# A mixture-of-experts loop adds each tile's rows to the output in two scatters of half the columns

## The chip, the cores and the metric

The program runs on one core of a Trainium2 chip. The metric is the device time of one execution in microseconds (us). Engines are called TensorE (PE in the profile, its weight loads PEld), VectorE (DVE), ScalarE (ACT), GpSimd (POOL) and SyncE (SP). A "q" behind an engine's name in a row marks an instruction of its queue: a register load, a wait, a branch or the issue of a DMA.

## What is computed

One decoder layer on x of 4 x 512 tokens with 512 columns: x + attention (16 heads, causal, quantised linear layers), then + a state space block over a second input, then + a mixture of experts. The change touches only the last part:

```python
probs = softmax(norm(x) @ router_w.T)          # 2048 tokens, 8 experts
scores, idx = top_k(probs, 2)
w = scores / sum(scores)
y = (silu(xn @ w_gate[e].T) * (xn @ w_up[e].T)) @ w_down[e].T    # 512 -> 352 -> 512
out = x + sum over a token's two experts of w * y
```

## The kernel before

The first three quarters of the time go to the front, the attention and the state space block, and to joining them (up to about 980 us). Then VectorE works out the routing: each of the 4096 pairs of token and expert gets a slot, slots of one expert lie together, and 128 slots make a tile. There are 39 tiles (`TILES`), each for one expert (`tile_e`). Slots that no token fills point to a row that no token of the tile has. GpSimd copies each token's row (512 columns, and five of bookkeeping: the token's number, whether the slot is empty, the second expert, two weights) into the DRAM tensor `slots_x` by 32 indirect DMAs, plain scatters (line 620). They wait for `r_slots`, which VectorE gives at line 1600. Meanwhile ScalarE and VectorE split the expert weights into two fp16 parts each (`split_weights`, `high_part`).

Then comes the expert loop, two tiles a turn, each engine with its own instruction order, tied by semaphores:

- SyncE loads tile j's rows from `slots_x` into `e_x[j % 2]` (line 511), once the tile's buffer was transposed (`e_tr`) and its indices read (`id_done`).
- TensorE, in the turn for tile j: two value loads of the expert numbers into registers (`expert`, line 1202), the transposes of tile j+1 (`rows_t`, line 1209), the transposes of the activations of tile j-1 (line 1229), gate and up products of tile j (lines 1221, 1222), the down product of tile j-1 (line 1239). All stand in one queue, in this order.
- ScalarE turns the transposed rows and activations into fp16 (lines 911, 916) and computes silu (line 921).
- VectorE computes the low fp16 parts (lines 1629, 1654), the weights and the output row of each slot (`row_ids`, lines 1634 to 1642, the last one writes `ids`), the product of gate and up (line 1649), and last `rows_out` (line 1660): the down product times the slot's weight into `e_y[j % 2]`. That waits for `y_home`, which tells that the tile before the last one, which used the same buffer, has left it.
- GpSimd adds tile j's rows to `out` in DRAM (`rows_home`, lines 624 to 630) by an indirect DMA with addition: 128 rows of 2 KB, one for each slot, at the rows in `ids`. A token appears in two tiles, possibly in two that follow each other, and an addition reads and rewrites its row, so GpSimd waits for the landing (`d_ey`) before it goes on, and only then tells `y_home`.

`out` was filled with x before (line 499). At the end SyncE waits for the last two landings (line 517), and every engine drains its queue.

Of the kernel before, what the change touches and what calls it, by code (L numbers as in the profile page):

```python
# [19 lines left out]
P = 128  # L20
NB, S, E = 4, 512, 512
KT = E // P
TOK = NB * S
TT = TOK // P
# [15 lines left out]

TILES = (2 * TOK) // P + NE - 1
LAST = TILES - 1
EW = E + 5
TOKEN, EMPTY, SECOND, WEIGHT = range(E, E + 4)
EPS = 1e-5
ROUND = 1.5 * 2.0**23
KB = 1024
# [4 lines left out]
ALU = mybir.AluOpType  # L52
ACT = mybir.ActivationFunctionType
AX = mybir.AxisListType.X
F32 = mybir.dt.float32
BF16 = mybir.dt.bfloat16
I32 = mybir.dt.int32
# [60 lines left out]
def decoder_layer(nc, x, ctx_t, w_attn_t, in_w_t, ssm_par, xp_t, dt_w_t, router_t, wg_t, wu_t, wd_t,  # L118
                  k_square, k_sel, k_shift, k_head, k_route, out):
    x_tok = x.rearrange("b (t p) c -> b p t c", p=P)  # L120
    with ExitStack() as ctx:
        base = (nc.sbuf_base + 63) // 64 * 64

        def at(name, offset, shape, dt):
            return nc.alloc_sbuf_tensor_at(name, shape, dt, offset=base + int(offset))
# [11 lines left out]
        def take(name, shape, dt, size):  # L137
            nonlocal o
            t = at(name, o, shape, dt)
            o += size  # L140
            return t
# [6 lines left out]
        h = take("h", [P, NH, S], F32, NH * 2 * KB)  # L148
# [34 lines left out]
        zeros = at("zeros", 131.75 * KB, [P, EW], F32)  # L183
# [44 lines left out]
        pad_p = take("pad_p", [P, 1], F32, 32)  # L228
# [13 lines left out]
        e_x = at("e_x", 136 * KB, [P, 2, EW], F32)  # L242
# [7 lines left out]
        e_aT = at("e_aT", 199 * KB, [P, 2, 2, FK, P], F16)  # L250
        e_y = at("e_y", 202 * KB, [P, 2, E], F32)
        j_n4 = at("j_n4", 198 * KB + 768, [P, 4, EW], F32)
        ids = at("ids", 207 * KB + 128, [P, TILES], I32)
        tile_f = at("tile_f", 207 * KB + 320, [P, TILES], F32)

        ro = 186 * KB + 256
# [4 lines left out]
        z16 = take("z16", [P, TT], F32, 64)  # L261
# [10 lines left out]
        sx = take("sx", [P, TT, NE], F32, 512)  # L272
        slf = take("slf", [P, 2, TT], F32, 128)
        tef = take("tef", [P, TILES], F32, 192)
        meta = take("meta", [P, TT, EW - E], F32, 320)
        w_tile = take("w_tile", [P, TILES], F32, 192)
        w_part = take("w_part", [P, 2, 2], F32, 32)
        iota_p = take("iota_p", [P, P], F32, 512)
# [3 lines left out]
        empty_t = take("empty_t", [P, TILES], F32, 192)  # L282
# [7 lines left out]
        tile_no = c_route[:, 2 * TT * NE:].rearrange("p (j e) -> p j e", e=NE)  # L290
# [17 lines left out]
        consts, zeroed = sem("consts"), sem("zeroed")  # L308
        wabs_done, wsum_done, wt_done = sem("wabs_done"), sem("wsum_done"), sem("wt_done")
        dve_steps, act_steps, pool_steps = sem("dve_steps"), sem("act_steps"), sem("pool_steps")  # L310
        dve_own, act_own, pool_own = sem("dve_own"), sem("act_own"), sem("pool_own")
# [34 lines left out]
        d_ey = [sem("d_ey0"), sem("d_ey1")]  # L346
# [6 lines left out]
        id_done, y_home = sem("id_done"), sem("y_home")  # L353
# [20 lines left out]
        def _(sp):  # L374
# [139 lines left out]
            sp.dma_start(e_x[:, 0], slots_xt[LAST]).then_inc(d_ex[0], 16)  # L514

            for c in range(2):
                sp.wait_ge(d_ey[c], 16 * ((TILES + 1 - c) // 2))


        @block.gpsimd  # L520
        def _(pool):
            own = Chain(pool, pool_own)
# [94 lines left out]
            for t in range(TT):  # L617
                pool.wait_ge(r_norm, t + 1)
                for j in range(2):
                    pool.indirect_dma_start(  # L620
                        out=slots_x, out_offset=bass.IndirectOffsetOnAxis(ap=slot[:, j, t:t + 1], axis=0),
                        in_=j_n4[:, t % 4], in_offset=None).then_inc(sc_done[t % 4], 16)

            def rows_home(j):
                pool.wait_ge(id_done, j + 3)
                pool.wait_ge(e_dev, j + 3)
                pool.indirect_dma_start(out=out, out_offset=bass.IndirectOffsetOnAxis(ap=ids[:, j:j + 1], axis=0),  # L627
                                        in_=e_y[:, j % 2], in_offset=None, compute_op=ALU.add).then_inc(d_ey[j % 2], 16)
                pool.wait_ge(d_ey[j % 2], 16 * (j // 2 + 1))
                pool.sem_inc(y_home, 1)  # L630

            pool.sem_inc(y_home, 2)
            for b in range(NB):
# [632 lines left out]
        def _(dve):  # L1266
# [8 lines left out]
            own.link(v.tensor_reduce(clip[:, 0:1], c_sq[:, 3], AX, ALU.add))  # L1275
            own.link(v.tensor_scalar(pad_p[:], clip[:, 0:1], -1.0, P - 1.0, ALU.mult, ALU.add))
            own.link(v.memset(zeros[:, E:EW], 0.0))
            v.memset(zeros[:, EMPTY:EMPTY + 1], 1.0).then_inc(zeroed, 1)
            v.tensor_copy(identF[:], c_sq[:, 0])
            v.tensor_copy(identB[:], c_sq[:, 0])  # L1280
            v.tensor_copy(maskQ[:], c_sq[:, 1])
# [314 lines left out]
            own.link(v.tensor_scalar(tile_f[:], tef[:], float(NE - 1), None, ALU.min))  # L1596
            own.mark(v.tensor_copy(meta[:, :, SECOND - E], ixf[:, 1]))
            own.mark(v.memset(meta[:, :, EMPTY - E], 0.0))
            own.link(v.tensor_scalar(meta[:, :, 0], tile_no[:, 0:TT, 0], float(P), pad_p[:, 0:1], ALU.mult, ALU.add))
            v.tensor_copy(tile_e[:], tile_f[:]).then_inc(r_slots, 1)  # L1600

            per_e = incl[:, :, TT - 1]
# [15 lines left out]
            own.link(v.tensor_copy(empty_e[:, 0:NE], bank[7][:, 0:NE]))  # L1618
            own.link(v.tensor_tensor(of_e[:], of_e[:], empty_e[:, None, :].broadcast_to([P, TILES, NE + 1]), ALU.mult))
            own.link(v.tensor_reduce(empty_t[:], of_e[:], AX, ALU.add))  # L1620
            split_weights(3)
            for c in range(4, CHUNKS):
                split_weights(c)
# [7 lines left out]
            def row_ids(j, c):  # L1631
                second, e = e_x[:, c, SECOND:SECOND + 1], tile_f[:, bass.ds(j, 1)]
                apart(dve, dve_steps)
                own.mark(v.scalar_tensor_tensor(out=w_part[:, c, 0:1], in0=second, scalar=e, in1=e_x[:, c, WEIGHT:WEIGHT + 1],
                                                op0=ALU.not_equal, op1=ALU.mult))
                own.mark(v.scalar_tensor_tensor(out=w_part[:, c, 1:2], in0=second, scalar=e, in1=e_x[:, c, WEIGHT + 1:EW],
                                                op0=ALU.is_equal, op1=ALU.mult))
                dve.wait_ge(dve_own, own.at + own.n)
                apart(dve, dve_steps)
                own.mark(v.tensor_tensor(w_tile[:, bass.ds(j, 1)], w_part[:, c, 0:1], w_part[:, c, 1:2], ALU.add))  # L1640
                apart(dve, dve_steps)
                v.scalar_tensor_tensor(out=ids[:, bass.ds(j, 1)], in0=e_x[:, c, EMPTY:EMPTY + 1],
                                       scalar=empty_t[:, bass.ds(j, 1)], in1=e_x[:, c, TOKEN:TOKEN + 1],
                                       op0=ALU.mult, op1=ALU.add).then_inc(id_done, 1)

            def act(j, c):
                dve.wait_ge(e_silu, j + 1)
# [88 lines left out]
```

## Time and profile before

| | us |
|---|---|
| median of 3 runs (lowest to highest) | 1327.57 (1326.19 to 1329.67) |
| the profiled execution | 1330.75 |
| its span, first to last instruction | 1328.9 |
| busy: TensorE / VectorE / GpSimd / ScalarE | 1011.2 / 923.7 / 709.0 / 632.9 |
| expert loop, first scatter's start to last one's | 1072.4 to 1318.1 |

The granted clock of TensorE is a share of full speed (1.00 is 2.4 GHz, 0.50 is 1.2 GHz). A row of busy times by windows gives the stretch, its length, the busy us of PE, PEld, DVE, ACT and POOL with the number of instructions, the granted clock, the mean busy share of the 16 DMA engines and what they moved in GB/s. A row of the timeline gives start, duration, engine, line, operation, what is written from what, a count, and in brackets the idle time of the engine ahead of it and what ended that. Matmuls overlap, so a merged row of several ends a little after the next may start; starts are what is compared here. An indirect DMA's row on GpSimd is the issue, not the flow of its bytes; its landing is told apart.

### The profile page before, as it was taken

To read this page: it belongs to the slowest core of one execution; us is meant where nothing else is said; L and a number is where in the kernel's file an instruction comes from. 1 tells how busy PE (TensorE), PEld (TensorE's weight loads), DVE (VectorE), ACT (ScalarE), POOL (GpSimd) and SP (SyncE) were. 2 spreads that over 40 slices of the span, in tenths; PEclk is the share of its full clock that TensorE was granted. 3 is DMA by queue.
4 is the path that set the end of the run, shared out by engine and by line. 5 is a ranking of instruction groups with operands and counts; after the bars stand their busy time and mean duration, and the time that the engine had idled before them with its cause. 6 is when DMAs were issued, how large, how long until landed. Compare 5 with 4: busy or idle time off the path is not lost.

```text
span 1328.9 us, 24961 instructions
## 1 busy us (share of the span) xinstructions
PE 1011.2 (76%) x5667; PEld 611.6 (46%) x5721; DVE 923.7 (70%) x1688; ACT 632.9 (48%) x1131; POOL 709.0 (53%) x561
## 2 busy tenths in 40 slices
PE   3585789878997888889878888845630299999995
PEld 1232345545554555455545554544430156666662
DVE  4996877897778778977897788577767444444442
ACT  3556455556565555565555555434338422222221
POOL 0003777797879778977797788300007412222221
PEclk9777799999999999999999989876655599999998
DMA  9930677678776877687668776454173334444443
GB/s 341 280 96 29 210 242 237 197 217 250 237 206 205 245 227 217 213 249 228 200 217 247 226 215 203 169 185 164 51 267 150 136 69 80 81 79 79 79 80 40
DMA packets 139641, 237.36 MB, mean 179 GB/s; under 512 B 15088, under 2 KB 40176, under 8 KB 139616
## 3 DMA queue, kind: packets, MB, share of 16 engines
q1 hardware_dynamic: 131440, 218.38, 54.0%
q0 software_dynamic: 8176, 18.70, 7.1%
q8 instruction: 9, 0.15, 0.0%
q14 instruction: 16, 0.13, 0.0%
HBM read 195.16 MB, written 41.86 MB: 178 GB/s over the span
## 4 chain that ended last, share of the span: by engine, by line
PE 32%; POOL 16%; issue 16%; DVE 13%; DMA 13%; SPq 5%; ACT 3%; DVEq 1%; POOLq 1%; ACTq 0%
POOL hC L573 7%; PE bank L1239 6%; PE bank L1221 5%; PE bank L1222 5%; DMA Bs<-bc_rows 4%; DMA Cs<-bc_rows 4%; SPq L432 3%; DMA k_parts<-parts_b 3%; PE bank L1018 3%; DVE h L1395 2%; POOL slots_x L620 2%; POOL dBu L566 2%; DVE mx L1414 2%; PE bank L1209 2%; PE bank L1061 2%
## 5 line engine op out<-in xcount | busy, mean ns | idle before, releaser
L573 POOL TENSOR_TENSOR hC<-h,Cs 128x512 f32<-128x512 f32 x256 | 333.2, 1318 | 9.0 <-PE bank L1018 3.8
L1395 DVE TENSOR_TENSOR_SCAN h<-bank,dBu 128x512 f32<-128x512 f32 x256 | 307.3, 1209 | 6.7 <-ACT bank L769 6.3
L1018 PE MATMUL bank<-hC,identF 128*128 128x512 f32 x512 | 288.5, 652 | 8.4 <-ACT uy L757 7.9
L769 ACT ACTIVATE bank<-delta,negA 128x512 f32 (+1 forms) x256 | 175.8, 687 | 223.8 <-DVE h L1395 223.4
L566 POOL TENSOR_TENSOR dBu<-du,Bs 128x512 f32<-128x512 f32 x128 | 163.3, 1276 | 111.6 <-DMA Bs<-bc_rows 102.8
L627 POOL DMA_INDIRECT out<-e_y,ids x39 | 60.8, 1559 | 210.0 <-DMA out<-e_y,ids 132.1
L1061 PEld LDWEIGHTS bank<-vf,pT 128*128 128x128 f32 x1280 | 166.8, 191 | 1.7 <-issue 0.5
L1061 PE MATMUL bank<-vf,pT 128*128 128x33 f32 x1280 | 165.1, 265 | 0.9
L818 ACT ACTIVATE pT<-bank,cqk 128x512 f32<-128x512 f32 (+3 forms) x256 | 131.0, 524 | 68.4 <-PE bank L1049 47.3
L1377 DVE TENSOR_TENSOR dBu<-bank,Bs 128x512 f32<-128x512 f32 x128 | 86.6, 676 | 97.4 <-DMA Bs<-bc_rows 97.3
L1221 PE MATMUL bank<-wg,e_xT 128*128 x468 | 141.3, 315 | 0.0
L1222 PE MATMUL bank<-wu,e_xT 128*128 x468 | 141.2, 315 | 0.0
L1033 PE MATMUL bank<-k_st,q_st 128*128 (+4 forms) x256 | 70.9, 314 | 81.3 <-DVE mx L1414 68.7
L1414 DVE TENSOR_REDUCE mx<-bank 128x1 f32<-128x128 f32 (+3 forms) x256 | 112.5, 478 | 16.8 <-PE bank L1035 16.5
L1018 PEld LDWEIGHTS bank<-hC,identF 128*128 128x128 f32 x512 | 83.6, 199 | 29.6 <-issue 17.0
L1046 PE MATMUL bank<-q_st,k_st 128*128 (+4 forms) x256 | 77.2, 301 | 18.2 <-ACT pT L818 9.5
L1033 PEld LDWEIGHTS bank<-k_st,q_st 128*128 (+1 forms) x256 | 26.3, 103 | 136.5 <-issue 122.3
L1239 PE MATMUL bank<-wd,e_aT 128*128 (+1 forms) x351 | 82.2, 379 | 1.3 <-DVE e_aT L1654 1.3
L1209 PE MATMUL bank<-identF,e_x 128*128 128x128 f32 x156 | 25.7, 288 | 63.9 <-DMA e_x<-slots_x 59.0
L921 ACT ACTIVATE e_s<-bank 128x352 f32<-128x352 f32 x39 | 18.1, 464 | 115.1 <-PE bank L1222 115.1
L1649 DVE SCALAR_TENSOR_TENSOR e_a<-bank,e_s 128x352 f32<-128x352 f32 x39 | 20.5, 525 | 70.3 <-ACT e_s L921 70.3
L911 ACT ACTIVATE e_xT<-bank 128x512 f16<-128x512 f32 x39 | 23.3, 597 | 90.2 <-PE bank L1209 90.2
(243 smaller groups left out, 1790.5 us busy)
## 6 DMA issues: line engine op xcount, KB each, us to landing
Bs<-bc_rows SPq DMA_DIRECT2D x256, 256.0 KB, 4.3
Cs<-bc_rows SPq DMA_DIRECT2D x256, 256.0 KB, 4.1
slots_x<-zeros SPq DMA_DIRECT2D x1, 10081.5 KB, 50.6
e_x<-slots_x SPq DMA_DIRECT2D x39, 258.5 KB, 3.6
q_st<-q_parts SPq DMA_DIRECT2D x64, 128.0 KB, 3.2
k_st<-k_parts SPq DMA_DIRECT2D x64, 128.0 KB, 4.7
wg<-in_wg_t SPq DMA_DIRECT2D x8, 704.0 KB, 8.8
wu<-in_wu_t SPq DMA_DIRECT2D x8, 704.0 KB, 9.3
```

Of the source, the lines that this page charges most:

```text
L566: nc.gpsimd.tensor_tensor(dBu[:, n % NDB], du[:, c], Bs[n % NBB][:], ALU.mult).then_inc(dBu_pool, 1)
L573: nc.gpsimd.tensor_tensor(hC[:, n % NHC], h[:, n % NH], Cs[n % NCC][:], ALU.mult).then_inc(hC_done, 1)
L769: nc.scalar.activation(ps_dA[(n + 2) % NDA][:], delta[:, nx % 2], ACT.Exp, scale=negA[:, nx % NG, (n + 2) % NST:(n + 2) % NST + 1]).then_i ...
L818: nc.scalar.activation(pT[:, i % NPT, 0:w], ps_sc[i % 2][:, 0:w], ACT.Exp, scale=cqk[:, 0:1]).then_inc(exp_done, 1)
L1018: mm(ps_y[:], identF[:], hC[:, n % NHC], start=n == 0, stop=n == NST - 1, skip_group_check=True).then_inc(y_acc, 1)
L1033: mm(ps_max[m % 2][:, 0:w], q_st[:, it % 2, hh, qt * P:(qt + 1) * P], k_st[:, it % 2, hh, 0:w], start=True, stop=False, skip_group_check=True)
L1061: last = mm(ps_o[hh % 2][:, qt * (HD + 1):(qt + 1) * (HD + 1)], pT[:, i % NPT, (qt - kt) * P:(qt - kt + 1) * P], vf[:, kt, hh], start=kt = ...
L1221: mm(bank[1 + c][:, 0:FI], xs, wg16[:, e, part, k], start=first, stop=final)
L1222: last = mm(bank[3 + c][:, 0:FI], xs, wu16[:, e, part, k], start=first, stop=final)
L1239: last = mm(bank[6 + c][:], a, wd16[0:w, e, part, f], start=f == 0 and n_term == 0, stop=f == FK - 1 and n_term == 2)
L1395: v.tensor_tensor_scan(h[:, n % NH], ps_dA[n % NDA][:], dBu[:, n % NDB], 0.0, ALU.mult, ALU.add).then_inc(scan_done, 1)
L1414: v.tensor_reduce(mx[:, qt, hh:hh + 1], ps_max[m % 2][:, 0:(qt + 1) * P], AX, ALU.max).then_inc(max_done, 1)
```

## The change

`rows_home` issues two scatters for each tile, each with 256 of the 512 columns. `out` is viewed as 4096 half rows; token t's halves are 2t and 2t+1. The first half waits for the landing of the first half of the tile in front, the second for that of the second half, and `y_home` for tile j-1 is told between the two issues of tile j. `d_ey` counts by halves instead of by buffers. To have the indices, the row of a slot carries two token entries (2t and 2t+1) instead of one, so it is 518 columns wide instead of 517; the number that empty slots are given is doubled; `row_ids` writes two indices for each tile.

```diff
-EW = E + 5
-TOKEN, EMPTY, SECOND, WEIGHT = range(E, E + 4)
+EW = E + 6
+TOKEN, EMPTY, SECOND, WEIGHT = E, E + 2, E + 3, E + 4
+EH = E // 2
...
-        ids = at("ids", 207 * KB + 128, [P, TILES], I32)
+        ids = at("ids", 206 * KB + 896, [P, 2, TILES], I32)
...
             for c in range(2):
-                sp.wait_ge(d_ey[c], 16 * ((TILES + 1 - c) // 2))
+                sp.wait_ge(d_ey[c], 16 * TILES)
...
+            out_h = out.rearrange("t (h c) -> (t h) c", h=2)
+
             def rows_home(j):
                 pool.wait_ge(id_done, j + 3)
                 pool.wait_ge(e_dev, j + 3)
-                pool.indirect_dma_start(out=out, out_offset=bass.IndirectOffsetOnAxis(ap=ids[:, j:j + 1], axis=0),
-                                        in_=e_y[:, j % 2], in_offset=None, compute_op=ALU.add).then_inc(d_ey[j % 2], 16)
-                pool.wait_ge(d_ey[j % 2], 16 * (j // 2 + 1))
-                pool.sem_inc(y_home, 1)
+                for half in range(2):
+                    if j:
+                        pool.wait_ge(d_ey[half], 16 * j)
+                    if j and half:
+                        pool.sem_inc(y_home, 1)
+                    pool.indirect_dma_start(out=out_h, out_offset=bass.IndirectOffsetOnAxis(ap=ids[:, half, j:j + 1], axis=0),
+                                            in_=e_y[:, j % 2, half * EH:(half + 1) * EH], in_offset=None,
+                                            compute_op=ALU.add).then_inc(d_ey[half], 16)
...
-            own.link(v.tensor_scalar(meta[:, :, 0], tile_no[:, 0:TT, 0], float(P), pad_p[:, 0:1], ALU.mult, ALU.add))
+            own.link(v.tensor_scalar(z16[:], tile_no[:, 0:TT, 0], float(P), pad_p[:, 0:1], ALU.mult, ALU.add))
+            for half in range(2):
+                own.mark(v.tensor_scalar(meta[:, :, half], z16[:], 2.0, float(half), ALU.mult, ALU.add))
+            dve.wait_ge(dve_own, own.at)
             v.tensor_copy(tile_e[:], tile_f[:]).then_inc(r_slots, 1)
...
             own.link(v.tensor_reduce(empty_t[:], of_e[:], AX, ALU.add))
+            own.link(v.tensor_scalar(empty_t[:], empty_t[:], 2.0, None, ALU.mult))
...
-                v.scalar_tensor_tensor(out=ids[:, bass.ds(j, 1)], in0=e_x[:, c, EMPTY:EMPTY + 1],
-                                       scalar=empty_t[:, bass.ds(j, 1)], in1=e_x[:, c, TOKEN:TOKEN + 1],
-                                       op0=ALU.mult, op1=ALU.add).then_inc(id_done, 1)
+                for half in range(2):
+                    ins = v.scalar_tensor_tensor(out=ids[:, half, bass.ds(j, 1)], in0=e_x[:, c, EMPTY:EMPTY + 1],
+                                                 scalar=empty_t[:, bass.ds(j, 1)],
+                                                 in1=e_x[:, c, TOKEN + half:TOKEN + half + 1], op0=ALU.mult, op1=ALU.add)
+                ins.then_inc(id_done, 1)
```

## Rows read from the trace of the kernel before

**Rows 1.** Busy by windows in the loop: stretch, length, engines' busy us, clock, DMA.

```profile
1100.00:1140.00 40.00, 39.58 (x249) 24.45 (x248) 18.58 (x49) 8.65 (x18) 9.49 (x7) 1.00 0.46 80
...
1260.00:1300.00 40.00, 39.29 (x249) 24.49 (x247) 19.11 (x50) 9.45 (x20) 9.42 (x7) 1.00 0.42 73
```

**Rows 2.** The chain that ended last, its end: start, us, what.

```profile
1311.96 5.26 DMA out<-e_y,ids
1318.06 1.56 POOL out L627
```

**Rows 3.** Timeline of GpSimd in the loop, the first scatter and two later ones.

```profile
1072.41 1.61 POOL L627 DMA_INDIRECT out<-e_y,ids  x1 [23.54 <-DVE e_y L1660]
...
1098.60 1.56 POOL L627 DMA_INDIRECT out<-e_y,ids  x1 [5.16 <-DVE e_y L1660]
1105.28 1.55 POOL L627 DMA_INDIRECT out<-e_y,ids  x1 [5.13 <-DMA out<-e_y,ids]
```

**Rows 4.** Timeline of TensorE, down products (L1239) and transposes (L1209) of some tiles.

```profile
1094.83 2.11 PE L1239 MATMUL bank<-wd,e_aT 128*128 x9
...
1101.12 2.11 PE L1239 MATMUL bank<-wd,e_aT 128*128 x9
...
1103.18 0.65 PE L1209 MATMUL bank<-identF,e_x 128*128 128x128 f32 x4
...
1107.58 2.11 PE L1239 MATMUL bank<-wd,e_aT 128*128 x9
...
1109.64 0.65 PE L1209 MATMUL bank<-identF,e_x 128*128 128x128 f32 x4
```

**Rows 5.** Waits from 1060 us on: who for what, us in total, times, longest.

```profile
POOL out L627 <- DMA out<-e_y,ids: 132.1, 27, 5.1
...
DVE e_y L1660 <- POOLq L630: 1.9, 2, 0.9
```

**Rows 6.** Value loads by line, four windows: ns min/median/max, first and last start.

```profile
L1202 PEldq TENSOR_LOAD <-tile_e x4: 296/308/324, 1060.4 to 1068.4; - x4
...
L1202 PEldq TENSOR_LOAD <-tile_e x2: 296/363/430, 1101.4 to 1102.3; - x2
...
L1202 PEldq TENSOR_LOAD <-tile_e x2: 309/653/997, 1107.5 to 1108.9; - x2
...
L1202 PEldq TENSOR_LOAD <-tile_e x3: 297/299/313, 1300.1 to 1306.5; - x3
```

**Rows 7.** Windows behind the scatter of 1105.28; last two columns: DMA share, GB/s.

```profile
1107.20:1107.80 0.60, 0.60 (x6) 0.33 (x5) 0.00 (x0) 0.00 (x0) 0.00 (x0) 1.00 1.03 62
1107.80:1108.40 0.60, 0.60 (x4) 0.29 (x3) 0.05 (x1) 0.46 (x1) 0.00 (x0) 1.00 0.24 14
1108.40:1109.00 0.60, 0.60 (x4) 0.29 (x3) 0.47 (x1) 0.00 (x0) 0.00 (x0) 1.00 0.70 227
1109.00:1110.60 1.60, 1.60 (x12) 1.01 (x10) 0.75 (x1) 0.27 (x1) 0.00 (x0) 1.00 1.04 216
```

**Rows 8.** Timeline of GpSimd ahead of the loop, one plain scatter of many alike.

```profile
1004.47 1.43 POOL L620 DMA_INDIRECT slots_x<-j_n,slot  x1 [0.30 <-issue]
```

**Rows 9.** Timeline of VectorE: two routing operations, then the index and what follows it.

```profile
992.09 0.22 DVE L1599 TENSOR_SCALAR meta<-c_route,pad_p 128x16 f32<-128x16 f32 x1
...
992.35 0.18 DVE L1600 CAST tile_e<-tile_f 128x39 int32<-128x39 f32 x1
...
1105.97 0.22 DVE L1642 SCALAR_TENSOR_TENSOR ids<-e_x,empty_t 128x1 f32 x1
1106.11 0.55 DVE L1654 TENSOR_TENSOR e_aT<-bank,e_aT 128x384 f16<-128x384 f32 x1
```

**Rows 10.** The end: last e_y, scatters' landing after their start, GpSimd's drain.

```profile
1314.15 0.75 DVE L1660 TENSOR_SCALAR e_y<-bank,w_tile 128x512 f32<-128x512 f32 x1 [2.30 <-PE bank L1239]
...
DMA to landing us min/median/max: 4.6/5.6/5.8
...
L121 POOLq DRAIN  x1: 5866/5866/5866, 1322.8 to 1322.8; - x1
```

More of the change, by code:

```diff
@@ L274, in decoder_layer @@
         tef = take("tef", [P, TILES], F32, 192)
-        meta = take("meta", [P, TT, EW - E], F32, 320)
+        meta = take("meta", [P, TT, EW - E], F32, 384)
         w_tile = take("w_tile", [P, TILES], F32, 192)
@@ L1277, in _ @@
             own.link(v.memset(zeros[:, E:EW], 0.0))
-            v.memset(zeros[:, EMPTY:EMPTY + 1], 1.0).then_inc(zeroed, 1)
+            v.memset(zeros[:, TOKEN + 1:EMPTY + 1], 1.0).then_inc(zeroed, 1)
             v.tensor_copy(identF[:], c_sq[:, 0])
```

## The prediction

> **What bounds the kernel now.** Everything the change does per tile lies in the last fifth of the span, the expert loop over 39 tiles, so I read that stretch only. First the busy times by windows [rows 1]: TensorE is busy for 39.3 to 39.6 of every 40 us at full granted clock, the other engines for less than half. That looks like a plain TensorE bound, with nothing for a scatter to give back. The chain that ended last says the same up to the last tile and then names the scatter [rows 2]: scatter 37 starts at 1311.96, scatter 38 can't start before 1318.06.
>
> The timeline of the scatters and of TensorE shows more [rows 3, 4]. From the scatter of tile 0 (1072.41) to that of tile 37 (1311.96) there are 37 periods, 239.55 us, so 6.474 us a tile. TensorE's shortest period is 6.29 (1094.83 to 1101.12). So 0.18 us a tile is lost, 6.8 us in all. The waits of GpSimd [rows 5] show who is near this period: 27 of 39 scatters started when the scatter in front had landed. A scatter takes 1.56 us on GpSimd and 5.1 us more until the next may start [rows 3], 6.66 together; this chain gets some slack back only when a tile on TensorE is late.
>
> How does a late scatter delay TensorE? Not through the buffers: VectorE waits for them twice in the whole loop, 1.9 us [rows 5]. It is the two value loads (line 1202) by which TensorE's queue reads the expert numbers ahead of the next transposes [rows 6]. Four loads ahead of the first scatter took 296 to 324 ns. Of the two loads of a tile in the loop, the second takes about 0.30, the first 0.43 to 1.0, and its end stands at a fixed distance from the scatter: 1101.4 + 0.43 is 3.23 us after the scatter at 1098.60 and 1107.5 + 1.00 is 3.2 after that at 1105.28. The first of these loads began 2.8 us behind its scatter, the second 2.2: the start varies, the end doesn't. Two tiles stand here for the 34 or so in the loop. Two loads that began 0.2 and 0.4 us after their scatters (1299.92 and 1306.10) took 0.30 [rows 6]. The windows of DMA traffic show the same stretch from the other side [rows 7]: from 1.9 to 3.1 us after a scatter's start the DMA engines move 14 to 62 GB/s, and 227 right after. So each scatter holds these loads until about 3.25 us after its start.
>
> That closes a path over two tiles, of four distances between rows [rows 3, 4, 6]: TensorE's down product to scatter, without waiting for a landing, 3.77 (1094.83 to 1098.60); scatter to the end of the held load 3.25; that to the transposes 1.25 (mean of 1.35 to 1103.18 and 1.14 to 1109.64); transposes to the down product of two tiles later 4.40 (1103.18 to 1107.58). Sum 12.67. Two periods now are 12.95. The 0.28 between them is what the scatters are late because they wait for a landing.
>
> **The change part by part.** *Removed:* the wait for the whole tile in front. The first half of tile j+1 needs the first half of tile j alone, which was issued a period earlier. If it has landed by then, a scatter starts as soon as its rows are ready, and the path is 12.67, 6.335 a tile: 37 x (6.474 - 6.335) = -5.2 us. What is late next is the held load itself.
>
> *Added:* a second scatter per tile, 128 rows again, each half as long. Its issue: GpSimd's plain scatters follow each other with 0.30 us idle between them [rows 8], so it starts 1.56 + 0.30 = 1.86 after the first. GpSimd then works 2 x 1.56 + 0.30 + 0.8 (wake-up) = 4.2 of a 6.4 us period: room enough. But it is a scatter with an addition of its own, and no row shows what one does 1.86 us behind another. Bounds for its hold on the value loads: from below less than nothing (if a hold goes with the bytes, the first half's own hold shrinks too, and the period falls to its floor of 6.29: 37 x 0.184 = -6.8 us), from above the same hold as today a second time, until 1.86 + 3.25 = 5.11 after the first half's start. With the upper one the first load is held until 3.25, the second load starts 0.4 us behind that (1108.5 to 1108.9 [rows 6]), at about 3.7. When does the second half's hold begin? The held stretch of today begins somewhere between 0.4 + 0.3 (a load that passed) and 2.2 (1107.5, a load that was held), so the second one's begins between 2.6 and 4.1. The second load needs 3.7 to 4.0. It is caught in most of that interval. Then from its end to the transposes 0.5 (mean of 0.58 and 0.43 [rows 4, 6]): 3.77 + 5.11 + 0.50 + 4.40 = 13.78, 6.89 a tile, 37 x (6.89 - 6.474) = +15.4 us. This holds itself up: with a longer period both loads start later, deeper in the second hold. I take the upper bound, because the end of today's hold stays at 3.2 to 3.3 whether DMA traffic was early or late, so it goes with the instruction, of which there are now two with as many rows each, rather than with the bytes.
>
> *The order on GpSimd and VectorE.* The wait for the second half of tile j-1 stands in front of the second half of tile j, and behind both stand all later scatters. The signal that frees the buffer is now given only after the first half of the next tile is issued, some 1.6 us after that starts; VectorE asks for it a period after the last e_y, over 4 us later. Nothing waits. The second index (line 1642) is 0.14 us apart from what follows it today [rows 9], so the correction of line 1654 comes 0.14 to 0.22 later; TensorE takes that up at 1107.58, 0.9 us after its end at 1106.66. Hidden. The queue of SyncE gets its release for the next load of e_x as much later and needs it a whole tile later. Hidden too.
>
> *Ahead of the loop:* two more small operations on the routing chain in front of r_slots. Where one waits for the other they stand 0.26 apart (992.09 to 992.35 [rows 9]); one of the two new ones waits, the other may follow at once. GpSimd's first scatters wait for them. +0.3, between 0.1 and 0.5. The doubled empty_t stands between weight splits while GpSimd issues plain scatters without a pause [rows 8]: nothing; uncovered, it would be 0.26. Rows longer by 4 bytes in 2068: nothing.
>
> *The tail.* Today scatter 38 starts at 1318.06 though its rows were ready at 1314.90 [rows 10]. After: the halves of tile 37 start at 1311.96 and 1313.82. A half lands after 3.8 to 4.6 (the whole's minimum is 4.6 [rows 10]; taken off is half of the 1.6 us in which the bytes flow [rows 7], or nothing). The first half of tile 38 starts 0.85 behind that landing (6.66 less 5.8), at 1316.6 to 1317.4, its second half at 1318.5 to 1319.3 and lands at 1322.3 to 1323.9, against 1322.8 now (where GpSimd's drain begins). -0.5 to +1.1; I take the middle, +0.3. The drain after it takes 5.87 [rows 10]; no row tells what it grows with. If with the number of indirect DMAs (32 + 39 now, 39 more), +3.2; I take 0, as nothing is left to move there.
>
> *Sum:* +15.4 + 0.3 + 0.3 = +16.0 on the span of 1328.9: 1344.9. The profiled execution took 1330.75, 3.18 over the median of the three timed runs (1327.57). Against that median: 1327.57 + 16.0 = 1343.6.
>
> **The rivals.**
> *The second half holds nothing that matters* (its hold joins the first's, or the second load slips through at 3.7): faster. It decides at the start of the second hold: past 4.0, the load is through. The path is 12.67: -5.2 + 0.6 gives 1323.0; if a half's hold is so short that the first load goes free too, the floor of 6.29 gives -6.8 + 0.6 = 1321.4. For it: today's second load is never held [rows 6], and the start of the hold isn't shown. Against it: 1.86 + 2.2 is the latest start that the rows allow. The Trainium skill speaks for this rival: SBUF — State Buffer, section "Who interferes with whom", has it that the DMA ports are apart from all engines' and that TensorE never waits on anyone. The trace differs for the queue's value loads, 0.43 to 1.0 us beside a scatter against 0.30 [rows 6], so I hold it for less likely.
> *No change:* the first halves land no sooner than the whole did, and the next tile's first half still waits: 6.66 a tile where landing decides, as now, and the second hold missing. +0.6: 1328.2. By the Trainium skill (DMA: Bandwidth & Descriptors, "Anatomy of one DMA", a fixed 2.0 us plus bytes over 436 GB/s) a half would land an estimated 0.30 us sooner, which makes 6.36 of that 6.66 and leaves little of such a wait.
> *A weak second hold,* by some tiles only or until some 4.3: between 1328 and 1338.
> *A long one:* if the two holds meet, the first load is held until 5.11 and the second follows: 3.77 + 5.11 + 1.25 + 4.40 = 14.53, 7.265 a tile, +29.3 + 0.6: 1357.5.
>
> **How the numbers follow.** Forecast 0.50 (1343.6). Second hold harmless 0.20 (1321 to 1323; 0.17 faster, 0.03 same, as 1323.6 is the limit). No change 0.11. Weak hold 0.12 (0.04 same, 0.08 slower). Long 0.07. About 0.3%, 4 us, is what a measurement of this kernel can tell from no change. Faster 0.17, same 0.18, slower 0.50 + 0.08 + 0.07 = 0.65. The range takes in the harmless case at its floor (1321) and the forecast with the costly tail (+0.8), the longer drain (+3.2) and a hold that ends 0.1 later, as its spread allows (37 x 0.05 = 1.9): 1349.5, so 1349. Only the long case is left out above.
>
> **What would show it.** Right: GpSimd's first halves start 0.8 us behind e_y without waiting for a landing, 39 second halves 1.86 behind them; the second value load of a tile is long and ends near 5.1 after the first half's start; periods near 6.9; TensorE idle ahead of the transposes; the stretch before the loop 0.3 longer. Wrong: second loads of 0.30 and periods of 6.3, or first halves that still wait for a landing, or VectorE waiting for the buffer.

## The result, and the profile after

After the change the kernel takes 1319.32 us (median of 20 runs), the kernel before beside it 1325.16 (20 runs): ratio 0.9953, 95% interval 0.9935 to 0.9970. That is 5.8 to 6.2 us or 0.47% faster, where 1343.6 was predicted. It lies just under the lower end of the range (1321) and close to the rival of a harmless second hold (1323.0, at its floor 1321.4). Part of that distance is the kernel before, which stood at 1327.57 in the forecast: as a difference the floor of this rival is -6.2.

The profiled execution took 1315.49 us (span 1313.6), against 1330.75 (span 1328.9). Of these 15.3 us, 8.6 lie ahead of the cast to tile_e (it ends at 983.9 in place of 992.5), in stages of which the change touches one small operation; the same stretch varies from 985 to 995 in the experiments below. So single times are not compared here, but three stretches: from the end of that cast to the first down product, the loop (first down product to that of tile 38) and the tail (from there to the end). They are read from TensorE's timeline, at the first weight load of each down product, which stands 0.15 us ahead of its matmul. The period is the mean from tile 1 to tile 36.

| kernel | cast to loop | loop | period | tail |
|---|---|---|---|---|
| before | 75.9 | 243.5 | 6.50 | 17.0 |
| after | 75.7 | 239.2 | 6.38 | 14.8 |

So the loop gives 4.3 us and the tail 2.2, together 6.5, about what the runs show. These are single executions: in two runs below whose edits leave that loop as it is, it takes 243.1 and 243.2, and in one of them, where the last scatter starts 0.6 us earlier, the tail is 16.2.

The windows, which answer to [rows 1], show TensorE still at full granted clock, now without the gaps in one of them, and GpSimd twice as busy:

```profile
1090.00:1130.00 40.00, 40.00 (x253) 25.02 (x252) 19.95 (x57) 8.65 (x18) 20.12 (x14) 1.00 0.50 81
1250.00:1290.00 40.00, 39.80 (x252) 24.95 (x250) 19.35 (x56) 9.11 (x19) 20.08 (x13) 1.00 0.49 76
```

GpSimd's timeline answers to [rows 3]: two scatters a tile, each 1.56 us as a whole one was, the second 1.86 behind the first.

```profile
1095.34 1.56 POOL L635 DMA_INDIRECT out<-e_y,ids  x1 [2.87 <-DMA out<-e_y,ids]
1097.20 1.55 POOL L635 DMA_INDIRECT out<-e_y,ids  x1 [0.30 <-issue]
1101.75 1.56 POOL L635 DMA_INDIRECT out<-e_y,ids  x1 [2.99 <-DMA out<-e_y,ids]
1103.61 1.55 POOL L635 DMA_INDIRECT out<-e_y,ids  x1 [0.31 <-issue]
```

VectorE's timeline, first the operations in front of the cast to tile_e and the index with the correction (they answer to [rows 9]), then two of its e_y:

```profile
983.18 0.21 DVE L1606 TENSOR_SCALAR z<-c_route,pad_p 128x16 f32<-128x16 f32 x1
...
983.73 0.18 DVE L1610 CAST tile_e<-tile_f 128x39 int32<-128x39 f32 x1
...
1093.84 0.75 DVE L1673 TENSOR_SCALAR e_y<-bank,w_tile 128x512 f32<-128x512 f32 x1 [1.03 <-PE bank L1246]
...
1096.39 0.35 DVE L1654 SCALAR_TENSOR_TENSOR ids<-e_x,empty_t 128x1 f32 x2
1096.66 0.55 DVE L1667 TENSOR_TENSOR e_aT<-bank,e_aT 128x384 f16<-128x384 f32 x1
...
1300.97 0.75 DVE L1673 TENSOR_SCALAR e_y<-bank,w_tile 128x512 f32<-128x512 f32 x1 [2.30 <-PE bank L1246]
```

The e_y of 1093.84 ends at 1094.59, and its first half starts 0.75 us later. That distance is 0.75 in 35 of 39 tiles, as in the kernel before where a scatter didn't wait for a landing; the others are the first, tiles 29 and 30 (where the half in front had landed over 2 us earlier) and the last. So no first half of the steady loop waits for one, although the list of waits, which answers to [rows 5], still names the landing as the last releaser:

```profile
POOL out L635 <- DMA out<-e_y,ids: 95.2, 33, 3.3
```

The landing was over by then: a half lands 3.7 to 4.3 us after its start (up to 4.7 at tile 0), and the next first half comes 6.3 to 6.4 us after it. The list's name for a releaser is not proof; the constant distance behind e_y is.

TensorE's timeline answers to [rows 4]: down products 6.41 and 6.29 apart, in turn. The short period is the floor of the kernel before; the long one comes once per turn of the loop's body, which has two tiles.

```profile
1091.59 2.11 PE L1246 MATMUL bank<-wd,e_aT 128*128 x9
...
1098.00 2.11 PE L1246 MATMUL bank<-wd,e_aT 128*128 x9
...
1104.29 2.11 PE L1246 MATMUL bank<-wd,e_aT 128*128 x9
```

The value loads (line 1209 now), in the whole loop and at two tiles, answer to [rows 6]:

```profile
L1209 PEldq TENSOR_LOAD <-tile_e x75: 296/305/532, 1058.8 to 1296.4; - x75
...
L1209 PEldq TENSOR_LOAD <-tile_e x2: 302/304/307, 1098.0 to 1098.8; - x2
...
L1209 PEldq TENSOR_LOAD <-tile_e x2: 304/305/306, 1104.7 to 1105.5; - x2
```

Both loads of a tile take 0.30 us. Of the first loads of the tiles in the loop's body 32 took over 0.4 us before, one now. Behind their first half (1095.34, 1101.75) the loads stand from 2.7 to 4.1 us. The forecast had both of them held there.

The windows of DMA traffic 1.96 to 2.56 and 2.56 to 3.16 us behind the first half of 1095.34 answer to [rows 7], where the second such window still had 14 GB/s:

```profile
1097.30:1097.90 0.60, 0.60 (x6) 0.40 (x5) 0.00 (x0) 0.00 (x0) 0.60 (x1) 1.00 0.83 75
1097.90:1098.50 0.60, 0.60 (x5) 0.31 (x4) 0.00 (x0) 0.23 (x1) 0.60 (x1) 1.00 1.20 159
```

Then the end: of the chain that ended last, the pieces that answer to [rows 2], and landing of all scatters and GpSimd's drain, which answer to [rows 10].

```profile
1298.77 3.74 DMA out<-e_y,ids
...
1303.29 1.10 POOL out L635
```

```profile
DMA to landing us min/median/max: 3.7/3.9/4.7
...
L122 POOLq DRAIN  x1: 8460/8460/8460, 1304.9 to 1304.9; - x1
```

The drain begins at 1304.9, ahead of the last landing (1308.8), since GpSimd no longer waits for its own last scatter; that wait was part of `rows_home`, which the change rewrote. It ends at 1313.4.

### The profile page after: what moved, and what is told of

Same layout as the page of the kernel before. It is cut to its first block, busy times and chain, and to the rows that moved or that the text cites. A ratio compares the mean times of both kernels' runs of the same rounds, so it can differ in the third digit from the quotient of the medians.

```text
span 1313.6 us, 25077 instructions
## 1 busy us (share of the span) xinstructions
PE 1000.0 (76%) x5667; PEld 607.1 (46%) x5721; DVE 928.7 (71%) x1730; ACT 633.1 (48%) x1131; POOL 769.9 (59%) x600
## 4 chain that ended last, share of the span: by engine, by line
PE 32%; POOL 16%; issue 15%; DVE 13%; DMA 13%; SPq 5%; ACT 3%; POOLq 1%; DVEq 1%; ACTq 0%
POOL hC L574 7%; PE bank L1246 6%; PE bank L1228 5%; PE bank L1229 5%; DMA Cs<-bc_rows 5%; DMA Bs<-bc_rows 3%; PE bank L1025 3%; DMA k_parts<-parts_b 3%; POOL slots_x L621 3%; SPq L433 3%; PE bank L1068 2%; POOL dBu L567 2%; DVE mx L1421 2%; DVE h L1402 2%; PE bank L1216 2%
## 5 line engine op out<-in xcount | busy, mean ns | idle before, releaser
L1402 DVE TENSOR_TENSOR_SCAN h<-bank,dBu 128x512 f32<-128x512 f32 x256 | 307.3, 1209 | 7.4 <-ACT bank L776 7.0
L635 POOL DMA_INDIRECT out<-e_y,ids x78 | 121.5, 1558 | 144.8 <-DMA out<-e_y,ids 95.2
L1025 PEld LDWEIGHTS bank<-hC,identF 128*128 128x128 f32 x512 | 81.8, 196 | 27.9 <-issue 11.3
L621 POOL DMA_INDIRECT slots_x<-j_n,slot x32 | 43.7, 1367 | 39.5 <-ACT j_n L906 30.7
```

The lines of the kernel that those rows point to most:

```text
L635: pool.indirect_dma_start(out=out_h, out_offset=bass.IndirectOffsetOnAxis(ap=ids[:, half, j:j + 1], axis=0), in_=e_y[:, j % 2, half * EH:( ...
L1025: mm(ps_y[:], identF[:], hC[:, n % NHC], start=n == 0, stop=n == NST - 1, skip_group_check=True).then_inc(y_acc, 1)
L1402: v.tensor_tensor_scan(h[:, n % NH], ps_dA[n % NDA][:], dBu[:, n % NDB], 0.0, ALU.mult, ALU.add).then_inc(scan_done, 1)
```

## The experiments

Three questions: is the loop's gain that of the removed wait or of the halves; why does the second half hold nothing; what is left, in the loop and in the tail. A value load is held when it takes longer than its usual 0.30 us because of a scatter. The main theory is that of the forecast's path (scatter, held value loads, transposes), now with holds that go with bytes; its rivals are a hold that goes with the instruction, a scatter that delays TensorE in another way, and an index operation that is hidden. Each run is one profiled execution, except the three timed ones. Loop and tail are read as above.

### The wait

**Whole tiles without the wait.** Odd tiles are added to a second tensor (their part is then missing from the output), so that no scatter needs the one in front; the release of its buffer comes a tile later.

```diff
...
-   indirect_dma_start(out=out, ...)
-   pool.wait_ge(d_ey[j % 2], 16 * (j // 2 + 1))
-   pool.sem_inc(y_home, 1)
+   indirect_dma_start(out=(out, out_odd)[j % 2], ...)   # rest of the call as it was
+   if j:
+       pool.wait_ge(d_ey[(j - 1) % 2], 16 * ((j - 1) // 2 + 1))
+       pool.sem_inc(y_home, 1)
...
```

> The kernel before with whole-tile scatters, but odd tiles are added to a second, zeroed tensor, so a scatter needn't wait for the tile in front (odd tiles' part is missing from the output). Shared: scatters start 0.75 us behind e_y, no wait for a landing. Theory A (the gain of the change is the removed wait alone): the period of the expert loop falls from 6.50 to about 6.38 us as in the changed kernel, although the first value loads are still held until 3.25 us after the scatter (12.67 for two tiles gives 6.34). Theory B (the gain needs the shorter hold of a half scatter): first loads held until 3.25, period 6.42 to 6.50, most of the gain missing.

Loop 238.6, period 6.36, tail 11.4. The removed wait alone brings all of the loop's gain and a little more (its short tail is that of the dropped last wait, below). The value loads at the two tiles whose scatters start at 1094.90 and 1101.18 are still held:

```profile
L1208 PEldq TENSOR_LOAD <-tile_e x1: 423/423/423, 1097.7 to 1097.7; - x1
...
L1208 PEldq TENSOR_LOAD <-tile_e x2: 304/510/717, 1103.8 to 1104.9; - x2
```

The ends, 1098.1 and 1104.5, are 3.2 and 3.3 behind the scatters, and 32 of the first loads took over 0.4 us. So with whole scatters the held load is what comes late next, as the prediction had it, and its path gives 6.36 where 12.67 / 2 = 6.335 was worked out.

**Halves with the whole wait.**

```diff
+   if j:
+       pool.wait_ge(d_ey[0], 16 * j)
+       pool.wait_ge(d_ey[1], 16 * j)
+       pool.sem_inc(y_home, 1)
    for half in range(2):
-       if j:
-           pool.wait_ge(d_ey[half], 16 * j)
-       if j and half:
-           pool.sem_inc(y_home, 1)
```

> The changed kernel, but the first half of a tile waits for both halves of the tile in front. Both theories: the landing of the second half (1.86 + 3.9 us after the first half's start) plus 0.85 sets a GpSimd chain of 6.6 to 6.7 us a tile, so the period is 6.6 to 6.7 and the loop slower than in the kernel before by 4 to 8 us. If instead the period stays at 6.38, the wait for the tile in front was never part of the path and only the shorter hold counts.

Loop 244.9, period 6.49, tail 22.7. The first halves fall further and further behind e_y, from 1.9 to 7.6 us. From tile 29 on VectorE has no buffer; from the list of waits, and GpSimd's last scatter on its timeline:

```profile
DVE e_y L1673 <- POOLq L633: 28.2, 10, 5.3
```

```profile
1319.52 1.55 POOL L635 DMA_INDIRECT out<-e_y,ids  x1 [0.30 <-issue]
```

The period of 6.6 to 6.7 that was expected throughout did not come: the scatters followed each other at about that pace, but TensorE did not feel it while VectorE had a free buffer. Over the first 28 periods it took 179.5 us, against 182.1 in the kernel before and 178.5 in the changed one; the loss comes behind that, most of it in the tail, where the late scatters are waited for. Over the whole kernel halves with the whole wait thus gain nothing; what the split buys is that each half waits only for its own.

**No value loads,** in both kernels (line 1202 or 1209 returns the constant 0, so expert 0 serves all tiles).

```diff
-   return pe.value_load(tile_e[0:1, bass.ds(j, 1)], min_val=0, max_val=NE - 1)
+   return 0
```

> The kernel before with expert 0 for every tile, so TensorE's queue has no value loads (the selection of the expert is left out). Theory A (scatters delay TensorE only through the held loads): TensorE runs at its floor of 6.29 or below until the scatters, at 6.4 to 6.6 us each, have fallen so far behind that VectorE waits for its buffer; then the scatter chain sets a period of 6.4 to 6.6, and y_home waits show. Theory B (TensorE was the bound all along): 6.29 throughout, no waits for y_home.

> The changed kernel with expert 0 for every tile and no value loads. Both: 6.29 or slightly below for every tile, no wait for a landing or for y_home, loop 3.0 to 3.5 us shorter than the changed kernel's 239.24 us from the first down product to the last.

Both loops take 236.1 us, every period of the loop's body 6.29. In the first kernel the scatters still start 0.8 to 1.7 us behind e_y, waiting for landings, and TensorE doesn't feel it; two of its down products:

```profile
1096.08 2.11 PE L1239 MATMUL bank<-wd,e_aT 128*128 128x512 f16 x9
1102.37 2.11 PE L1239 MATMUL bank<-wd,e_aT 128*128 128x512 f16 x9
```

So a scatter delays TensorE through the value loads, and no other way shows. What was expected besides, scatters that fall behind until VectorE lacks a buffer, did not come: they kept the pace of 6.29, and no wait for a buffer is listed. The changed kernel loses 3.1 us on them too, though hardly any is held: something there must make them late.

### The hold

**Probes.** SyncE reads tile_e six times a tile, behind its load of e_x; four kernels: before, after, before with scatters that don't add, before with only rows 0 to 63 of each tile scattered.

```diff
    sp.dma_start(e_x[:, c], slots_xt[i * 2 + c]).then_inc(d_ex[c], 16)
+   for n in range(6):
+       sp.value_load(tile_e[0:1, n:n + 1], min_val=0, max_val=NE - 1)
```

The third kernel has also the first of these two edits, the fourth the second:

```diff
-   in_=e_y[:, j % 2], in_offset=None, compute_op=ALU.add)
+   in_=e_y[:, j % 2], in_offset=None)
```

```diff
-   ap=ids[:, j:j + 1], axis=0), in_=e_y[:, j % 2],
+   ap=ids[0:P // 2, j:j + 1], axis=0), in_=e_y[0:P // 2, j % 2],
```

> The kernel before, with six extra value loads on SyncE's queue behind each load of a tile's rows, as probes of the hold. If a scatter with addition holds value loads of any queue, SyncE's loads that meet the stretch from 2.1 to 3.25 us after a scatter's start are long and end at about 3.25, all others take about 0.3 us. If the hold is TensorE's own, all take 0.3. The period stays at 6.45 to 6.50.

> The changed kernel with the same probes. If the hold goes with the bytes of a scatter: two short holds a tile, from 2.1 to about 2.75 and from 4.0 to about 4.6 us after the first half's start. If it goes with the rows or the instruction: 2.1 to 3.25 and 4.0 to 5.1. Period 6.38 to 6.42.

> The kernel before with SyncE's probes, and the expert loop's scatters write their rows instead of adding them (so out holds the last written product alone). Theory: the hold belongs to the addition, which has to read the rows it adds to; then no value load is held, landings come after about 3.5 us as for the plain scatters ahead of the loop, nothing waits, period 6.35 to 6.40. Rival: the hold belongs to any indirect DMA's start; then loads that meet 2.1 to 3.3 us are held as before and the period is 6.34 to 6.45.

> The kernel before with the probes, each scatter with the first 64 rows of a tile at full width (the other 64 are left out of the sum): the bytes of a column half in half the rows. If the hold goes with bytes, it ends near 2.7 us after the scatter's start as a column half's does; if with the length of a row, it ends at 3.3 as a whole tile's does. Either way the landing comes earlier (about 4.0), so nothing waits for the tile in front and the period is 6.34 to 6.40.

In the kernel before, one scatter of GpSimd's timeline, and by line the probes that began 2.2 and 3.2 us behind it:

```profile
1198.11 1.56 POOL L629 DMA_INDIRECT out<-e_y,ids  x1 [5.21 <-DVE e_y L1662]
```

```profile
L513 SPq TENSOR_LOAD <-tile_e x1: 703/703/703, 1200.3 to 1200.3; - x1
...
L513 SPq TENSOR_LOAD <-tile_e x1: 263/263/263, 1201.3 to 1201.3; - x1
```

Over all 198 probes the picture is the same: begun 1.9 to 3.0 us behind a scatter they are held, until 3.36 at the latest; begun earlier or later they take 0.26 to 0.29. The end is not one fixed time, as the prediction read it: probes begun up to 2.2 were through at 2.2 to 3.2, those begun from 2.3 on at 3.2 to 3.4. The hold is no matter of TensorE: it meets SyncE's loads too. In the changed kernel, the two halves of a tile and the probes behind them:

```profile
1199.88 1.56 POOL L637 DMA_INDIRECT out<-e_y,ids  x1 [2.88 <-DMA out<-e_y,ids]
1201.74 1.57 POOL L637 DMA_INDIRECT out<-e_y,ids  x1 [0.30 <-issue]
```

```profile
L514 SPq TENSOR_LOAD <-tile_e x1: 548/548/548, 1202.0 to 1202.0; - x1
...
L514 SPq TENSOR_LOAD <-tile_e x2: 262/262/262, 1202.9 to 1203.4; - x2
...
L514 SPq TENSOR_LOAD <-tile_e x1: 397/397/397, 1203.9 to 1203.9; - x1
```

Behind the first half one is held until 2.7, two pass at 3.0 and 3.5, one is held at 4.1 until 4.5. Over all probes: held when begun at 2.0 to 2.3 (ends 2.45 to 2.73) and, nearly all, at 3.8 to 4.1 (ends 4.2 to 4.7), free between. TensorE's two loads, from 2.7 to 4.1, go through this gap.

What sets the length? With half the rows, whole ones, a scatter and two probes behind it:

```profile
1193.87 1.40 POOL L629 DMA_INDIRECT out<-e_y,ids  x1 [4.91 <-DVE e_y L1662]
```

```profile
L513 SPq TENSOR_LOAD <-tile_e x1: 378/378/378, 1196.1 to 1196.1; - x1
...
L513 SPq TENSOR_LOAD <-tile_e x1: 261/261/261, 1196.7 to 1196.7; - x1
```

The first ends 2.6 behind the scatter. Over all probes the holds end at 2.1 to 2.65, like a half's; so among scatters that add, of the two sizes tried, the length goes with the bytes and not with the number of scatters, of rows or with a row's length. All but one of TensorE's loads in this kernel's loop are free: 236.6 us, period 6.30. A scatter without addition (0.96 us on GpSimd in place of 1.56, landing after 2.7) still holds a load, only earlier, until 2.0 to 2.24, though its bytes are those of a whole tile: for this run the theory expected no hold, its rival one until 3.3, and both were wrong. Loop 236.6 there too.

### What is left in the loop

**The index operation.** In the changed kernel the loads are reached 0.13 us later behind the down product than before (0.16 and 0.58 against 0.02 and 0.45, the second number where the loop turns; means over tiles 2 to 32). What stands in front of them is VectorE's correction (act_low), whose release TensorE's queue takes ahead of the down product and of the loads. First the second index operation alone is moved behind it (row_ids now ends with the first), then in both kernels the whole of row_ids.

```diff
    row_ids(j + 1, c)
    act_low(j - 1, c)
+   index(j + 1, c, 1)
```

```diff
-   row_ids(j + 1, c)
    act_low(j - 1, c)
+   row_ids(j + 1, c)
```

> The changed kernel, with VectorE's second index operation moved behind the correction (act_low) of its turn of the loop. Theory: that operation in front of the correction is what makes TensorE come to its value loads 0.13 us later behind the down product in each turn of the loop's body, and costs 0.14 us a turn. Then the loads start 0.02 and 0.45 us behind the down product as in the kernel before, the turns' periods fall from 6.41-6.50 to 6.29-6.35, and the loop takes 236.5 to 237.5 us in place of 239.24. Rival (the index operation is hidden, as predicted, and something else makes the turns longer, such as the second half's hold on the loads): loads, periods and loop stay as they are.

> The kernel before, whole scatters and all waits as they were, with VectorE's work on the next tile's index and weight (five small operations) moved behind the correction (act_low) of the turn. Theory: the value loads are reached 0.7 us or more earlier, about 1.5 us behind a scatter, in front of its hold (2.0 to 3.3), so both pass in 0.30 and the path over the hold opens without any halves: periods 6.29 to 6.35, loop 236 to 238 us in place of 243.5, total about 6 us under the kernel before. Rival (the loads can't come earlier, as TensorE has the down product in front of them, or the wait for the landing alone sets the period): loop 243 to 244, total as before.

> The changed kernel with the same move of VectorE's work on the next tile's index and weight behind the correction. Theory: with the loads in front of the first half's hold nothing keeps TensorE from its floor: every period 6.29, loop 236.1 us in place of 239.24, tail 14.8 as in the changed kernel; total some 3 us under the changed kernel and 9 under the kernel before. Rival (the index work then delays the scatters, whose later hold meets the loads): loop 238 or more.

| kernel | loop | period | tail | us, median | ratio to before |
|---|---|---|---|---|---|
| after, second index later | 237.0 | 6.31 | 15.1 | one run | |
| before, row_ids later | 236.2 | 6.29 | 16.2 | 1316.77 (11 runs) | 0.9946 (0.9917 to 0.9976) |
| after, row_ids later | 236.2 | 6.29 | 14.9 | 1316.45 (12 runs) | 0.9932 (0.9912 to 0.9952) |

With one operation moved, the loads stand at 0.02 and 0.44 again. Of VectorE's timeline there, the first index operation, the correction and the second:

```profile
1096.00 0.22 DVE L1656 SCALAR_TENSOR_TENSOR ids<-e_x,empty_t 128x1 f32 x1
1096.13 0.55 DVE L1670 TENSOR_TENSOR e_aT<-bank,e_aT 128x384 f16<-128x384 f32 x1
1096.60 0.21 DVE L1656 SCALAR_TENSOR_TENSOR ids<-e_x,empty_t 128x1 f32 x1
```

The correction starts 0.13 behind the first index in place of 0.27 (1096.39 to 1096.66 above), and the loop is 2.3 us shorter: that is what the second index operation cost. The second kernel shows the larger point. Its scatters are whole, wait for landings as before (up to 1.97 us behind e_y), and every period is 6.29. Two scatters and the loads behind them:

```profile
1096.44 1.56 POOL L627 DMA_INDIRECT out<-e_y,ids  x1 [5.02 <-DMA out<-e_y,ids]
1102.65 1.56 POOL L627 DMA_INDIRECT out<-e_y,ids  x1 [4.66 <-DMA out<-e_y,ids]
```

```profile
L1202 PEldq TENSOR_LOAD <-tile_e x2: 299/300/300, 1097.4 to 1098.2; - x2
...
L1202 PEldq TENSOR_LOAD <-tile_e x2: 301/304/306, 1103.3 to 1104.1; - x2
```

They start 0.7 to 1.7 us behind the scatter, ahead of its hold (earlier than the 1.5 expected, as the scatters are later too); over the loop's body five loads were still held. The down products there:

```profile
1098.07 2.11 PE L1239 MATMUL bank<-wd,e_aT 128*128 x9
1104.36 2.11 PE L1239 MATMUL bank<-wd,e_aT 128*128 x9
```

The wait for the landing was never the cost in itself; in the kernel before it put the hold onto the loads. In the changed kernel with row_ids later the loads do not all come ahead of the first half's hold, as was expected: in nearly every tile one of the two begins at 1.9 to 2.3 and takes 0.33 to 0.49 us. The period is 6.29 all the same: a short hold on loads that come this early costs nothing here.

### What is left in the tail

**GpSimd's last wait,** dropped in the kernel before and put back in the changed one.

```diff
+   if j < LAST:
        pool.wait_ge(d_ey[j % 2], 16 * (j // 2 + 1))
        pool.sem_inc(y_home, 1)
```

```diff
    for j in range(TILES):
        rows_home(j)
+   for half in range(2):
+       pool.wait_ge(d_ey[half], 16 * TILES)
```

> The kernel before, in which GpSimd doesn't wait for the landing of its own last scatter (SyncE still does). Theory: 2.2 us of the change's gain come from that wait, which the change drops too, and have nothing to do with the halves. Then the loop stays at 243 to 244 us and 6.50 a tile, GpSimd's drain starts about 1 us behind its last scatter instead of behind the landing at 4.6, and the stretch from the last down product to the end is 1.5 to 3 us shorter than 16.95. Rival (the tail's gain is that of the shorter halves): the drain starts earlier but ends at the same time behind the last landing, and the stretch stays at 16.5 to 17.

> The changed kernel, in which GpSimd waits at its end for the landing of both halves of the last tile, as the kernel before waits for its whole one. Theory (the drain grows with the number of indirect DMAs issued): in the kernel before without that wait the drain ended 2.95 us behind the last landing (39 scatters), in the changed kernel 4.54 (78 scatters); with the wait before it 5.97 for 39. So here the drain should start 0.1 behind the last landing and last 5.87 + 1.59 = 7.5 us, and the stretch from the last down product to the end should be 14.78 + 3.0 = 17.8 us. Rival (the 1.59 us come from the two halves still in flight when the drain starts): with both landed, the drain lasts 5.87 as in the kernel before, and the stretch is 16.2 us. Loop as in the changed kernel, 239 us.

The drain of the first and of the second kernel:

```profile
L121 POOLq DRAIN  x1: 7700/7700/7700, 1313.2 to 1313.2; - x1
```

```profile
L122 POOLq DRAIN  x1: 5335/5335/5335, 1321.4 to 1321.4; - x1
```

In the first the loop stays (243.2) and the tail falls from 17.0 to 12.9. About 1.1 of the 4.1 us are the last scatter's, which starts 5.1 us behind the last down product in place of 6.1 and lands 0.15 sooner; the edit does not touch that. The other 3.0 are the drain's: it ends 2.95 us behind the last landing (1318.0) in place of 5.97. In the changed kernel it ends 4.54 behind it; of 78 scatters or of two halves in flight? With the wait back it begins when they have landed and lasts 5.3 us, not the 7.5 of a drain that grows with the number of scatters, and not more than the 5.87 of 39. So it doesn't grow with their number. That two halves in flight make the 1.6 us is what remains; it was not tried by itself and is not shown. The tail there is 15.8: the wait is worth 1.0 us in the changed kernel.

**Both edits with whole scatters:** row_ids behind the correction, no last wait, nothing in halves.

> The kernel before, whole scatters, with two edits of the earlier experiments together: VectorE's work on the next tile's index and weight behind the correction, and no wait of GpSimd for the landing of its last scatter. If the two gains are independent, as the theory has it, the loop takes 236.2 us and the stretch from the last down product to the end 12.9 to 13.2 (drain to end 2.95 behind the last landing), 11.2 us less than the kernel before and 5 us less than the changed kernel, in about 1313.5 us; halves of their own then bring nothing. Rival (the two share a gain, since a faster loop makes the last scatters later behind their rows): 1316 us or more, as with the first edit alone.

Median 1313.93 us (6 runs) against 1325.72, ratio 0.9915 (0.9885 to 0.9945). Loop 236.2, tail 13.0, against 243.5 and 17.0: the two add up, 11.3 us by the stretches and 11.8 by the medians. Since the loop stands at its floor of 6.29 a tile, halves have nothing left to give in it.

## Why the prediction was wrong

- **Removed wait, -5.2 us: right.** By itself (whole tiles without the wait) it is 243.5 - 238.6 = -4.9, with the held load late next. The path by which it works, down product, scatter, held load, transposes, is shown by the kernels without value loads.
- **Added hold, +15.4 us: wrong, and the main miss.** The step that failed is the choice between the two bounds: the hold "goes with the instruction". It goes with the bytes: a whole tile's runs from about 1.9 to 3.3 us behind the scatter's start, a half's from 2.0 to 2.7, and the second half's from 3.8 to 4.7 behind the first's start. The forecast had a load held until 3.25, then one until 5.11. Instead the first half's hold ends as the loads arrive and the second's begins as they leave. So the term measured nothing where +15.4 stood, and even less than nothing: all but one of the held loads of [rows 6] are gone as well. The rows of one size of scatter couldn't tell bytes from instruction; that the end of the hold stayed near 3.2 (3.05 to 3.43 over the loop's held loads) fits both. The lower bound, named at -6.8, was what happened: with the second index moved away the loop is -6.5.
- **The two rules that were weighed.** The Trainium skill (SBUF — State Buffer, "Who interferes with whom"), by which the DMA ports are apart from all engines' and TensorE waits on nobody, was the rule for the harmless case. The case came, but not by that rule: the probes on SyncE and TensorE's own loads were held by up to 0.8 us (whole scatters) and 0.4 us (halves), and passed only by their time. From the Trainium skill (DMA: Bandwidth & Descriptors, "Anatomy of one DMA", a fixed 2.0 us plus bytes over 436 GB/s) 0.30 us was estimated between the landing of a half and of a whole. Measured minima are 3.7 and 4.6, so 0.9.
- **Second index operation, "hidden": wrong.** The correction does come 0.13 us later, as said, but the 0.9 us of slack are those of the down product's matmuls alone. TensorE's queue takes the release earlier and reaches the value loads behind it, so the loads come 0.13 later; in the loop's turns that costs 0.13 to 0.2 each, 2.3 us in all.
- **Ahead of the loop, +0.3: right.** From the operation of line 1606 to the cast 0.55 us (983.18 to 983.73) in place of 0.26.
- **Buffers, SyncE's queue: right.** VectorE didn't wait for a buffer in the changed kernel, other than in the one with the whole wait.
- **Tail, +0.3: wrong by 2.5.** Issue and landing gave -0.7 where -0.5 to +1.1 stood: the last second half starts 6.3 behind the last down product and lands after 3.7, in the kernel before 6.1 and 4.7. The drain gave the other -1.4, where 0 was taken. What was overlooked is in the diff: GpSimd's own wait behind its last scatter falls away, and its drain runs beside the landing. The -0.7 is one execution against one, and no more than the start of the last scatter varies in the kernel before (6.1 here, 5.4 with probes).
- **The rival that came** is the harmless second hold, at a chance of 0.20. It came in its stronger form, with the first load free too. That both loads fit is partly luck: the latest second loads of the steady loop begin 3.76 us behind the first half and take 0.34, and a probe begun at 3.83 was held. With what the runs give for its terms, loop -6.5, second index operation +2.3, stretch ahead of the loop +0.3 and tail -2.2, the sum is -6.1 us.

## What to carry to other kernels

When a short queue instruction is held by a transfer, ask what the hold's length goes with before multiplying it: measure a transfer of half the size. Slack seen at an engine's arithmetic is not slack of its queue; look for the register loads and waits that its queue reaches ahead. And before splitting a transfer to escape a collision, try moving either party in time: here one line moved behind another gave the loop more than the halves did.

## What the runs showed of the hardware

A load of a register from SBUF, 0.30 us on TensorE's queue and 0.26 on SyncE's, is held by an indirect DMA that adds 256 KB when it begins 1.9 to 3.0 us behind that DMA's start, until 3.4 at the latest, and by one of half as many bytes until 2.7 at the latest; without addition the hold of 256 KB comes earlier (a load begun at 1.5 was held) and ends by 2.24. An indirect DMA that adds takes 1.56 us on GpSimd whether its 128 rows are 2 KB or 1 KB, and 1.40 with 64 rows; one that doesn't add, of the same 128 rows of 2 KB, 0.96. GpSimd's drain at the end takes 5.3 to 5.9 us when its DMAs have landed, and ends 2.95 (one in flight) or 4.54 us (two halves) behind the last landing when it is let run beside them.
